# A graph network on one core: block numbers and ring slots as ready made 32 bit words

### What is the reference?

```python
h = jnp.maximum(_layernorm(x, axis=-1), 0.0)
x = x + _L0_gnn_ref(h, ...)   # 10 hops: h = 0.9 * segment_sum((h*norm_src)[src], dst) * norm_dst + 0.1 * h0
x = x + _L1_gnn_ref(...)      # 3 graph convolutions with edge weights
# L2, attention:
alpha = jnp.sum(qi * kj, axis=-1) / math.sqrt(C)      # kj = k[src] + e
ex = jnp.exp(alpha - amax[tgt])                       # amax, den: per destination
agg = jax.ops.segment_sum(a[:, :, None] * vj, tgt, num_segments=n)
# L3, messages:
msg = jax.nn.relu(concatenate([edge_feat, hid[src]]) @ W1 + b1)
msg_sum = jax.ops.segment_sum(msg, dst, num_segments=N_NODES)
```

### What was edited?

Build gets one word a visit, which holds the bank's offset (bank x 512), and one word for every five visits with the number of freed bank pairs that is needed. It loads 24 words for 20 visits. They lie in three rows of `work`. Attention and messages get two tables in `vis`, the block and the ring slot of each visit, one word each, and load eight words at a time. None of these loads has a range check any more, and the values are used as they are loaded, but for one mask in build's wait. VectorE writes the larger tables in the first stage.

```diff
@@ -44,13 +44,15 @@
 TP = 10
 NBATCH = -(-V0 // TP)
 GV = 5
-NG5 = -(-V0 // GV)
 VT = NBATCH * TP
+LEG = 2 * TP
+NLEG = VT // LEG
+WALK = LEG + LEG // GV
+WALK_AT = 6160
+BOUNDED = "the table is written from values that are clamped when it is made"
 CW = NCH * BB
 CAW = CW + NCH + 1
 BANKS = 8
-JBITS = 9
-JMAX = 1 << JBITS
 ROW, COL, CHUNK, WHI, WLO = range(5)
 VISW = 640
...
@@ -64,11 +66,13 @@
 GROUP = DC // P
 WDOWN = 2.0 ** -10
 NDC = -(-NDST // DC)
-BLOCK1, ENDS, BLOCK2 = 0, 32, 96
+ENDS = 32
+PLACES = {"block": (64, 0), "slot": (96, VISW // 4)}
+WALK_ROWS = (0, 32, 64)
 R = 8
 RT = 64
-NWORDS = V2P // 4
-WORDS = 2
+ROW_HOLDS = VISW // 2
+LEG2 = 8
 FAR = 1 << 20
 
...
@@ -135,9 +139,15 @@
         self.landed_e = [sem(f"landed_e{i}") for i in range(R)]
         self.landed_q = [sem(f"landed_q{i}") for i in range(R)]
 
-    def steps(self):
-
-        return self.vis[BLOCK1:BLOCK1 + 1, :].bitcast(I32)[:, 0:NG5]
+    def walk(self, i):
+
+        row = WALK_ROWS[i]
+        return self.work[row:row + 1, WALK_AT:WALK_AT + NLEG // 3 * WALK].bitcast(I32)
+
+    def leg(self, g):
+
+        i, at = divmod(g, NLEG // 3)
+        return self.walk(i)[:, at * WALK:(at + 1) * WALK]
 
     def ends(self):
...
@@ -151,9 +161,12 @@
 
         return self.tabs5()[:, i, :]
 
-    def blocks2(self):
-
-        return self.vis[BLOCK2:BLOCK2 + 1, :].bitcast(I32)[:, 0:NWORDS]
+    def walk2(self, what, v, n):
+
+        row, behind = PLACES[what]
+        if v >= ROW_HOLDS:
+            row, v = 0, v - ROW_HOLDS + behind
+        return self.vis[row:row + 1, :].bitcast(I32)[:, v:v + n]
 
     def counts(self):
...
@@ -327,16 +340,17 @@
             j1 = schemes[0]["jv"][:, 1:V0P + 1]
             dve.wait_ge(s_tvs, 2)
             chain(dve.tensor_scalar(valid, j1, float(J0 - 1), None, ALU.min))
+            pairI = tmp.bitcast(I32)
             chain(dve.tensor_copy(jI, valid))
+            chain(dve.tensor_scalar(pairI, jI, 1, None, ALU.arith_shift_right))
             chain(dve.tensor_scalar(jI, jI, BANKS - 1, None, ALU.bitwise_and))
-            chain(dve.tensor_copy(tmp, jI))
-            five = tmp[BLOCK1:BLOCK1 + 1, 0:GV * NG5].rearrange("p (k u) -> p k u", u=GV)
-            newest = valid[BLOCK1:BLOCK1 + 1, 0:GV * NG5].rearrange("p (k u) -> p k u", u=GV)[:, :, GV - 1]
-            code = steps[BLOCK1:BLOCK1 + 1, :]
-            chain(dve.scalar_tensor_tensor(code, five[:, :, GV - 1], float(BANKS), five[:, :, GV - 2], ALU.mult, ALU.add))
-            for u in range(GV - 3, -1, -1):
-                chain(dve.scalar_tensor_tensor(code, code, float(BANKS), five[:, :, u], ALU.mult, ALU.add))
-            chain(dve.scalar_tensor_tensor(m.steps(), code, float(JMAX), newest, ALU.mult, ALU.add))
+            n = VT // 3
+            for i, row in enumerate(WALK_ROWS):
+                to = m.walk(i).rearrange("p (g w) -> p g w", w=WALK)
+                part = lambda v: v[row:row + 1, i * n:(i + 1) * n]
+                chain(dve.tensor_scalar(to[:, :, 0:LEG], part(jI).rearrange("p (g v) -> p g v", v=LEG), 512, None, ALU.mult))
+                newest = part(pairI).rearrange("p (g q u) -> p g q u", g=NLEG // 3, u=GV)[:, :, :, GV - 1]
+                chain(dve.tensor_scalar(to[:, :, LEG:WALK], newest, 1, None, ALU.add))
 
             dve.wait_ge(s_tv, 3)
...
@@ -382,13 +396,18 @@
                 chain(dve.scalar_tensor_tensor(m.rel2[:, h, :], j2, -float(BD), m.rel2[:, h, :], ALU.mult, ALU.add))
             chain(dve.tensor_copy(m.src2[:, :, :], src2F))
 
-            own = valid[BLOCK2:BLOCK2 + 1, 0:V2P]
-            chain(dve.tensor_scalar(own, j2[BLOCK2:BLOCK2 + 1, :], float(J2 - 1), None, ALU.min))
-            four = own.rearrange("p (k u) -> p k u", u=4)
-            word = tmp[BLOCK2:BLOCK2 + 1, 0:NWORDS]
-            chain(dve.scalar_tensor_tensor(word, four[:, :, 3], float(JPAD), four[:, :, 2], ALU.mult, ALU.add))
-            chain(dve.scalar_tensor_tensor(word, word, float(JPAD), four[:, :, 1], ALU.mult, ALU.add))
-            chain(dve.scalar_tensor_tensor(m.blocks2(), word, float(JPAD), four[:, :, 0], ALU.mult, ALU.add))
+            own, tile2 = valid[:, 0:V2P], tmp[:, 0:V2P]
+            ownI, tileI = jI[:, 0:V2P], pairI[:, V2P:2 * V2P]
+            chain(dve.tensor_scalar(own, j2, float(J2 - 1), None, ALU.min))
+            chain(dve.tensor_tensor(tile2, iotaF[:, 0:V2P], own, ALU.subtract))
+            chain(dve.tensor_copy(ownI, own))
+            chain(dve.tensor_copy(tileI, tile2))
+            chain(dve.tensor_scalar(tileI, tileI, RT - 1, None, ALU.bitwise_and))
+            for what, table in (("block", ownI), ("slot", tileI)):
+                for v, n in ((0, ROW_HOLDS), (ROW_HOLDS, V2P - ROW_HOLDS)):
+                    to = m.walk2(what, v, n)
+                    row = PLACES[what][0] if v == 0 else 0
+                    chain(dve.tensor_copy(to, table[row:row + 1, v:v + n]))
 
 
...
@@ -468,21 +487,21 @@
 
         @block.tensor
         def _(pe):
-            def codes(g, n):
-                _, xs = nc.values_load_multi_w_load_instructions(m.steps()[:, bass.ds(g, n)], [mybir.EngineType.PE], min_val=0,
-                                                                 max_val=JMAX * BANKS ** GV - 1)
-                return xs
-
-            def group(x, b, half, k, n=GV):
-
-                rows, cols = slots[k]
-                if half == 0:
-                    pe.wait_ge(oh_ready, b + 1)
-                pe.wait_ge(freed, ((x & (JMAX - 1)) >> 1) + 1)
-                for u in range(n):
-                    t = GV * half + u
-                    bank = (x >> (JBITS + 3 * u)) & (BANKS - 1)
-                    to = lambda c0, c1: m.PS[:, bass.ds(bank, 1), c0:c1].rearrange("p b c -> p (b c)")
+            flat = m.PS[:, :, :].rearrange("p b c -> p (b c)")
+
+            def leg(g):
+                _, xs = nc.values_load_multi_w_load_instructions(m.leg(g), [mybir.EngineType.PE], min_val=0, max_val=(BANKS - 1) * 512,
+                                                                 skip_runtime_bounds_check_because=BOUNDED)
+                return xs[0:LEG], xs[LEG:WALK]
+
+            def batch(b, places, needed):
+
+                rows, cols = slots[b % 2]
+                pe.wait_ge(oh_ready, b + 1)
+                for t in range(min(TP, V0 - b * TP)):
+                    if t % GV == 0:
+                        pe.wait_ge(freed, needed[t // GV] & 255)
+                    to = lambda c0, c1: flat[:, bass.ds(places[t] + c0, c1 - c0)]
                     pe.matmul(to(CW, CW + CAW), rows[:, 0, t, :], cols[:, t, :], start=False, stop=True, skip_group_check=True)
                     pe.matmul(to(0, CW), rows[:, 1, t, :], cols[:, t, 0:CW], start=False, stop=True, skip_group_check=True)
                     pe.matmul(to(0, CW), rows[:, 2, t, :], cols[:, t, 0:CW], start=False, stop=True, skip_group_check=True).then_inc(vis_done, 1)
@@ -492,10 +511,10 @@
                 ins = pe.matmul(m.PS[:, b, 0:CW + CAW], blank[:, 0, 0:P], blank.rearrange("p t c -> p (t c)")[:, 0:CW + CAW], start=True, stop=True)
                 if b % 2:
                     ins.then_inc(freed, 1)
-            for g in range(NG5):
-                if g % 8 == 0:
-                    xs = codes(g, min(8, NG5 - g))
-                group(xs[g % 8], g // 2, g % 2, g // 2 % 2, min(GV, V0 - g * GV))
+            for g in range(NLEG):
+                places, needed = leg(g)
+                for u in range(2):
+                    batch(2 * g + u, places[u * TP:(u + 1) * TP], needed[u * (TP // GV):(u + 1) * (TP // GV)])
 
         @block.scalar
...
@@ -1214,28 +1233,24 @@
     return -(-(T1 - t % R) // R) * 16
 
 
-class Blocks:
-
-
-
-    def __init__(self, nc, m, eng):
-        self.nc, self.m, self.eng = nc, m, eng
-        self.loaded, self.first = {}, 0
+class Walk:
+
+
+
+    def __init__(self, nc, m, what, eng):
+        self.nc, self.m, self.what, self.eng = nc, m, what, eng
+        self.loaded = {}
 
     def of(self, v):
 
-        g = v // (4 * WORDS)
+        g = v // LEG2
         if g not in self.loaded:
-            n = min(WORDS, NWORDS - g * WORDS)
-            _, xs = self.nc.values_load_multi_w_load_instructions(self.m.blocks2()[:, g * WORDS:g * WORDS + n], [self.eng], min_val=0,
-                                                                  max_val=JPAD ** 4 - 1)
+            n = min(LEG2, V2P - g * LEG2)
+            most = {"block": J2, "slot": RT}[self.what] - 1
+            _, xs = self.nc.values_load_multi_w_load_instructions(self.m.walk2(self.what, g * LEG2, n), [self.eng], min_val=0, max_val=most,
+                                                                  skip_runtime_bounds_check_because=BOUNDED)
             self.loaded = {g: xs, **{k: x for k, x in self.loaded.items() if k == g - 1}}
-        u = v % (4 * WORDS)
-        return (self.loaded[g][u // 4] >> (6 * (u % 4))) & (JPAD - 1)
-
-    def slot(self, v):
-
-        return (v + RT - self.of(v)) & (RT - 1)
+        return self.loaded[g][v % LEG2]
 
```

(10 more changed lines are left out.)

### What does the profiler show before the change?

How to read it: one execution, slowest core, us unless ns; L and a number is a source line. 1 busy time by engine, 2 the same in 40 slices (tenths; PEclk the granted TensorE clock), 3 DMA queues, 4 the chain that set the end, 5 groups by cost and what they waited for, 6 DMA issues and landing times. The chain is left out here.

```text
span 4103.0 us, 80080 instructions
## 1 busy us (share of the span) xinstructions
PE 3139.2 (77%) x17480; PEld 1972.5 (48%) x17480; DVE 1986.4 (48%) x6935; ACT 1606.3 (39%) x4621; POOL 1627.3 (40%) x1766
## 2 busy tenths in 40 slices
PE   3788788879997797577777777777866778787877
PEld 2444444444443343455566656556643444444445
DVE  6656666556656115344444444444673444444442
ACT  1555555413322001233333333333453444444445
POOL 2000000024333001666666666666106666666660
PEclk7899898999998998687777777877977888888885
DMA  1111111125557995322222222222112222222220
GB/s 38 57 59 57 57 59 59 51 93 193 188 177 261 406 360 185 65 54 55 54 55 54 55 54 53 54 55 54 40 28 56 66 63 66 64 66 63 66 61 13
DMA packets 417722, 370.64 MB, mean 90 GB/s; under 512 B 175608, under 2 KB 342232, under 8 KB 417336
## 3 DMA queue, kind: packets, MB, share of 16 engines
q1 hardware_dynamic: 365912, 315.65, 23.8%
q0 software_dynamic: 46144, 48.98, 6.5%
q10 hardware_dynamic: 5280, 1.23, 0.1%
HBM read 279.65 MB, written 86.00 MB: 89 GB/s over the span
## 5 line engine op out<-in xcount | busy, mean ns | idle before, releaser
L1451 POOL DMA_INDIRECT big<-row_table,src x806 | 761.5, 945 | 487.3 <-issue 183.4
L1870 POOL DMA_INDIRECT big<-message_table,src x610 | 612.0, 1003 | 394.5 <-DVE big L2000 172.1
L1476 PE MATMUL banks<-big 97*128 x902 | 399.8, 534 | 148.6 <-issue 138.1
L1492 PE MATMUL banks<-big 128*128 x1804 | 349.0, 326 | 174.8 <-ACT big L1508 110.1
L486 PE MATMUL banks<-work 128*128 128x226 f16 x1197 | 350.3, 293 | 138.6 <-issue 131.0
L1492 PEld LDWEIGHTS banks<-big 128*128 128x128 f32 x1804 | 312.4, 244 | 202.5 <-issue 202.1
L1909 PE MATMUL banks<-big 128*128 128x512 f16 x1225 | 395.6, 441 | 4.4 <-DVE big L1988 4.4
L850 PE MATMUL banks<-big,work 128*128 128x512 f16 (+1 forms) x1750 | 352.1, 359 | 22.3 <-DVE work L984 17.4
L1541 DVE TENSOR_REDUCE big<-banks 128x1 f32<-128x256 f32 x451 | 189.4, 420 | 332.5 <-PE banks L1476 183.8
L1508 ACT COPY big<-banks 128x256 f32<-128x256 f32 x451 | 169.8, 377 | 439.5 <-remote 194.0
L1918 PEld LDWEIGHTS banks<-big 128*64 128x64 f32 x1804 | 173.8, 164 | 343.6 <-issue 343.0
(11 more groups left out here) (338 smaller groups left out, 5835.8 us busy)
## 6 DMA issues: line engine op xcount, KB each, us to landing
big<-weights_halves SPq DMA_DIRECT2D x16, 6400.0 KB, 20.8
weights_dense<-work SPq DMA_DIRECT2D x196, 200.0 KB, 1.9
work<-weights_dense SPq DMA_DIRECT2D x196, 200.0 KB, 2.7
weights_halves<-work SPq DMA_DIRECT2D x98, 400.0 KB, 2.6
big<-q_table SPq DMA_DIRECT2D x451, 64.0 KB
big<-in_ef SPq DMA_DIRECT2D x403, 64.0 KB
big<-in_ea SPq DMA_DIRECT2D x403, 32.0 KB
big<-row_table,src POOLq DMA_INDIRECT x806
```

Source lines behind the costliest of these rows:

```text
L1451: po.indirect_dma_start(rows[:, t % RT, s, 0:D], None, x_t.rearrange("a p c -> (a p) c"), bass.IndirectOffsetOnAxis(ap=m.src2[:, s, t:t + ...
L1476: pe.matmul(psS[v % 2], qT[v % R][0:XW, :], XF[0:XW, bass.ds(slot, 1), :].rearrange("p t e -> p (t e)"), start=False, stop=True).then_inc( ...
L1492: ins = pe.matmul(psA[v % 2], PT[v % 2][:, s * P:(s + 1) * P], rows[:, bass.ds(slot, 1), s, :].rearrange("p t c -> p (t c)"), start=(s == ...
L1870: po.indirect_dma_start(G[n % R][:, s, :], None, g_t.rearrange("a p c -> (a p) c"), bass.IndirectOffsetOnAxis(ap=m.src2[:, s, t:t + 1], ax ...
```

### How fast was the old version?

| what | value |
|---|---|
| measured time, median of 3 | 3700.72 us (3697.89 to 3705.23) |
| span of the profiled execution | 4103.0 us |
| instructions in the profile | 80080 |
| TensorE matmuls busy | 3139.2 us (77%) |
| VectorE busy | 1986.4 us (48%) |
| ScalarE busy | 1606.3 us (39%) |
| GpSimd busy | 1627.3 us (40%) |
| granted TensorE clock, mean | 0.832 |
| span 160 to 700 us (build): TensorE, VectorE, ScalarE busy | 432.19, 332.02, 304.84 of 540 us |
| span 1650 to 3100 us (attention): TensorE, VectorE, GpSimd busy | 1046.23, 667.26, 781.72 of 1450 us |
| span 3250 to 4100 us (messages): TensorE, VectorE, GpSimd busy | 674.42, 343.17, 488.88 of 850 us |

### What did the forecast say?

Register work interrupting TensorE's instruction stream was taken to leave the tensor engine idle on issue. Build's 158 us and 210 us for attention and messages, less table writes, gave 360 us; half, 185 us, was taken: 3515 us, range 3420 to 3610.

### What happened to the run time?

New time over old: 0.9271, so faster.

The kernel took 3432.09 us (3429.68 to 3435.64) where the one before took 3700.72 us: 268.6 us less, a ratio of 0.9271 with a 95% interval of 0.926 to 0.9282. The forecast was 3515 us in a range of 3420 to 3610.

A forecast was written before the change was run, and what follows sets the result against it.

The forecast's parts named there:

- price of unpacking: In build, two register operations of 36 ns a visit for unpacking: 1197 x 72 ns = 86 us saved.
- build's loads would save 57 us: In build, 60 loads of 24 words at 0.75 us, 45 us, against 30 x 3.41 = 102 us: 57 us saved.
- the wait for freed banks: In build, the freed wait was to give some 15 us more.
- attention and messages would give 105 us each, before halving: Each stage: 65 us of slot operations (451 x 4 x 36 ns) plus 40 us from 57 loads without two checks.
- that floor: In attention, GpSimd's gathers: 806 x 0.945 us = 762 us busy.
- the 487 us of idle time: In attention, GpSimd's idle time beside its gathers, read as room for a gain.
- Halving the sum for what is off the path: About 360 us of tensor sequencer time, not all on the path; half taken: 185 us.
- the forecast's own 5 us for the tables: Extra table writes on VectorE were to cost about 5 us.
- the 343 us of idle time on issue: In messages, idle weight loads of TensorE put down to issue: 343 us in the profile before.
- all of the gap beyond the load's own 0.591 us was checks: In build, an eight-word load opens a 3.41 us gap but itself takes 0.591 us; the rest is checks.

### Why the prediction had the side right and the size and places wrong

**The main cause.** Some 245 of the 268.6 us are gained in build, the stage that makes the weight matrix visit by visit. With build alone as it was the kernel took 3677.4 us against 3432.1 us. And within build it is the unpacking, the two register operations that cut a visit's bank number out of a packed word: with nothing but a shift and a mask per visit put back, the kernel took 3652.1 us, 220.0 us more, and build 674 us against 452. TensorE's sequencer runs these operations one after the other in front of the visit's first weight load, and so a visit of 0.27 us of back-to-back matmuls became one of 0.43 to 0.45 us. What holds build after the change was not tried, but there is little left to gain from TensorE's side alone: VectorE is busy for 427 of the stage's 452 us, where it was busy for 429 of 699 us before.

**The forecast's price of unpacking, 1197 x 72 ns = 86 us, was the term mis-sized most.** It took the 36 ns of duration that the trace shows for a register operation. The operations start 97 ns apart. Two of them are 194 ns; the median visit shrank by 0.177 us (0.447 to 0.270 us), and 1197 x 0.177 us = 212 us, beside the 220 us measured. The clock has a share in those: the granted clock in build was 0.87 with the two operations back and 1.00 without, and in the trace with them back some 300 visits at the lower of the two levels took 0.52 us in the median against 0.44 us for the others, some 25 us by estimate. The clock is not the cause, though: the kernel before without its range checks had a granted clock of 0.99 in build, and its median visit still took 0.447 us. No run changes the clock alone. The Trainium skill, "Perfetto Trace Analysis", section "Sequencer-only Instruction (DRAIN, etc)", says that the profiler's window holds the execution alone, while fetch and decode come before it and the semaphore push behind it. By that rule a duration is less than what the instruction costs the sequencer, and the traces agree: 36 ns shown, 97 ns from start to start.

**The forecast that build's loads would save 57 us was wrong.** It took 0.75 us for a load of 24 words, drawn on from 0.537 us for two and 0.591 us for eight. The load measured 1.85 us. With its neighbours it leaves the weight loads idle for 1.93 us (1.95 us in the median); 60 such gaps are about 116 us, while the 30 gaps of 3.41 us before were 102 us. So the loads cost some 14 us more instead of 57 us less. A load of 24 words costs as much for each word as one of eight (77 and 74 ns); what grew is the number of words, 48 for 40 visits instead of eight. The new loads took back what dropping the checks gave: with the checks alone left out, and words of the old form, the gap of a load was 1.11 us and the kernel before fell by 73.3 us to 3633.0 us.

In the sum of build, 247 us, some 222 us come with the two register operations, and checks, grouping and larger loads net to the other 25 us. The checks' 73 us may therefore not be added to the 220. The term that the forecast had too small beside them is the wait for freed banks, put at 15 us: a visit that begins a group of five took 0.69 us in the median before, and 0.53 us with the new tables and the two operations put back. For some 200 such visits that is about 32 us, an estimate from these two medians.

**The forecast that attention and messages would give 105 us each, before halving, was wrong.** With attention alone as it was the kernel took 26.4 us more, and with messages alone 6.3 us more, and some 5.6 us of either may be the shift between the two sets of runs. In attention the gathers of GpSimd, 1.25 us apart, were the pace already: 1006.2 us from the first to the last with the old form, 1005.3 us with the new. The freed time of TensorE turned into waits for gathered rows, 87.1 us before the transposes' matmuls with the old form there and 222.4 us with the new. Only behind the last gather, where no tile arrives any more, does a shorter visit shorten the stage: 99.5 us became 75.5 us. With half of the gathers replaced by plain transfers attention fell from 1074 to 883 us, so they do hold it. The prediction had named that floor, but counted the 945 ns of a gather and not the 1.25 us of its spacing, and read the 487 us of idle time beside it as room. With the old form in attention alone those gathers were idle for 249 us, which is the 0.30 us between one and the next; the rest was in the one profile before. The Trainium skill, "Perfetto Trace Analysis", section "What "DMA-bound" means", names this case, in which the issuing engine's descriptor work and not the data sets the pace. The page wants a track solid with DMA slices, and the trace agrees in part: GpSimd shows 0.94 us of every 1.25 us as busy (755 of the 999 us from 1415 to 2414) and waits 16 us in all for another engine, while the 16 DMA engines are busy at 0.30 of their time in that stretch.

What holds messages was not tried. Its step back raised the idle time on issue before the weight loads of the sums by 83 us (197.4 to 280.6 us) and the stage by 5 us, so for the most part it isn't that sequencer. The traces point at gathers here too: messages has 610 of them, 1.25 us apart in the median, which take 800 of the stage's 836 us from the first to the last with the new form and 794 us with the old. Behind the last one the stage runs on for 44 us with the new form and 54 us with the old.

**Halving the sum for what is off the path was a mean of two errors.** The real split is nearly all or nothing: in build all of the sequencer's time was on the path, and more than the durations showed; in attention and messages nearly none of it was. The wrong terms partly made up for one another: 185 us was forecast, 268.6 us came, and that the range held is luck and not a sign that the places were right. (The 185 us is half of 158 + 210 = 368 us; with the forecast's own 5 us for the tables taken off, the half is 181.5 us.)

**The profile before misled in two stages.** Attention took 1348 us and messages 996 us in the profile before; with the same instructions in each of them put back alone they took 1099 and 841 us. The two differences, 249 and 156 us, make 405 us, as much as the 402 us by which that profile was longer than the measured time. The idle time beside the gathers, which the forecast for attention read as room, was in good part that stretch. For messages it was not the stretch that misled: of the 343 us of idle time on issue that the forecast cited, 280.6 us stood in the undisturbed run with the old form too, and only some 5 us of the stage hung on what the change took away. Build was 699 us in the profile before and with its old form put back, and could be trusted.

### What carries over to other kernels?

Price an operation of an engine's sequencer by the distance from its start to the next start, not by its duration, and look whether it stands between matmuls that would otherwise touch: that, and not the size of the words or the checks, made ready made offsets worth 220 us here. Take the table's form so that the value loaded is the value used, but count the words that it needs: a word cost some 75 ns to load here, by eight or by 24, and six times as many words took back what the range checks had cost. Where a profile is longer than the measured time, find out stage by stage where before idle time in it is counted as a gain, and compare a stage with the pitch of the slowest steady issuer beside it (here a gather every 1.25 us).

### What did the runs show that was not expected?

- A register operation of TensorE's sequencer shows 36 ns and occupies 97 ns.
- A word load of TensorE takes 0.537 us for two words, 0.591 us for eight and 1.85 us for 24 (these in another tensor and 60 times over). From two words to eight it hardly grows, from eight to 24 it grows in proportion; where it turns was not tried.
- Eight range checks lengthen the gap of a load from 1.11 to 3.41 us, 0.29 us each, although the rows show 146 and 18 ns for the two instructions of a check. So not all of the gap beyond the load's own 0.591 us was checks, as the forecast had it: 1.11 us is left without them.
- The granted clock in build, a mean of 0.90 before, was 1.00 after. In the trace before, the matmuls behind the 3.41 us gap of a load first run at 0.27 us and then for a stretch at about 0.37 us. The 1.70 us gaps of the kernel after leave the mean at 1.00, but with the two operations a visit put back it was 0.87.
- GpSimd's 120 copies in build took 300 ns in the mean before and 954 ns after, with the same work. With the two operations a visit put back they took 275 ns again. Why was not tried; VectorE is busy for 95% of build after.
- The profile before was longer than the measured time by 402 us, nearly all of it in attention and messages. Neither the old form in one of the two stages nor the old form without checks in all of them was stretched so (3456.3, 3442.3 and 3634.8 us of span). Why the one profile was is open.
